# Decoder layer: the feed-forward stage joined to the one program per engine, its rows turned by VectorE and placed through DRAM

## The chip, the cores and the metric

One core of one Trainium2 chip runs the whole layer. The core's engines work side by side, each on its own instruction stream and ordered against the others by semaphores: TensorE (PE, its weight loads shown apart as PEld), VectorE (DVE), ScalarE (ACT), GpSimd (POOL), and SyncE (SP), which here only issues DMAs. The metric is the device time of one execution in microseconds (us), as the median of repeated runs.

## The reference

```python
def _L0_ffn_ref(x, W_g, W_u, W_d):
    def rms_norm(x, eps=EPS):                     # EPS = 1e-08
        mean, var = jnp.mean(x, -1, keepdims=True), jnp.var(x, -1, keepdims=True)
        return (x - mean) / jnp.sqrt(var + eps)
    def activation_quant(x):
        s = 127.0 / jnp.max(jnp.abs(x), axis=-1, keepdims=True)
        return jnp.clip(jnp.round(s * x), -128, 127) / s
    def ternary_matmul(x, w):
        return jnp.matmul(x, jnp.sign(w).T)
    xq = activation_quant(rms_norm(x))
    g = jax.nn.silu(ternary_matmul(xq, W_g))
    u = ternary_matmul(xq, W_u)
    return ternary_matmul(g * u, W_d)
x = _layernorm(x + _L0_attn_ref(x, W_K, W_Q, W_V, W_O), axis=-1)
x = _layernorm(x + _L0_xattn_ref(x, ctx, ctx, gamma), axis=-1)
x = _layernorm(x + _L0_ffn_ref(x, W_g, W_u, W_d), axis=-1)
```

x is 4 batches of 512 tokens by 512 features. Self-attention has 16 heads of 128, cross attention 8 heads of 64, the hidden width of the feed-forward stage is 2048. All is float32.

## The kernel before

**Stages.** Self-attention runs first, over 16 heads by 4 batches. Cross attention follows: its work is cut into 128 units, unit u being token tile u % 4 of head (u // 4) % 8 of batch u // 32. In each unit PE transposes the softmax rows of unit u+2, makes the scores of unit u+10, and multiplies values by probabilities for unit u, in three passes over high and low halves (L1163 to L1190). DVE takes the row maximum of unit u+10 (`tile_max`, L1285) and the low half of unit u+2 (`turned_lo`, L1292); `reciprocals` (L1296) stands at the third unit of each head; `beside` (L1327) puts norm work of the residual `acc` between. A score bank is used again only when ScalarE's exponential of the unit two before has read it (`scores_tile`, L1126), so DVE can lag the scores by one or two units. From unit 118 on there are no scores left to make.

**Both attention stages are one program per engine** (`decoder_layer`): each engine runs from one into the other with no barrier. The feed-forward stage `ffn` is another block behind it: every engine branches there when all of the first block is done.

**The feed-forward stage** goes through the 4 batches in order, with the 2048 hidden rows of each in 16 tiles. A tile is: 4 bf16 matmuls of 512 columns for the gate and 4 for the up half (`gate_up`, L1573), DVE's scaling of the gate bank by the quantisation step of each token (L1681), silu on ACT (L1641), DVE's product (`product`, L1670), ACT's high half (`hi`, L1635), GpSimd's low half (`split_lo`, L1526), and 8 matmuls into the four output banks (`down`, L1585). PE issues `gate_up` of tile t+2 ahead of `down` of tile t. `gate_up` of t+2 waits for the product of tile t, since it takes over its banks; `down` of t waits for the low half of t. Silu outputs, products and their halves have two buffers each.

**What is written out at a batch's edge.** The tokens must lie along the free dimension for `gate_up`. So the quantised rows `xq` are transposed by PE with an identity (`turn_x`, L1555: 16 transposes) and copied out by ACT (L1620), and the steps are spread over partitions by 4 matmuls (`spread_steps`, L1564) and another ACT copy (L1625). For the first batch this stands ahead of everything in the stage. For later ones `turn_x` and `spread_steps` stand around `down` of tile 14, and after tile 15 DVE adds the four output tiles to `acc` (L1710) before it starts the next batch's tile 0; PE starts a batch with `gate_up` of tiles 0, 1 and 2 and only then its first `down`.

**Normalising and quantising the next batch** is DVE work put between the scaling and the product of a tile, in blocks of four token tiles: at tile 5 the statistics, at 6 the apply of the second layer norm, at 8 and 9 the same for the norm of the quantiser, at 10 the maximum, at 11 the scaling, at 12 rounding and spread. For batch 0 the same work stands in the last 32 units of cross attention (`beside` with `norm_beside`, L217 to L230), one instruction a unit, and its rounding (L1461) and spread (L1468) behind them. The 16 DMAs that load the down weights `wdT` stand at the start of the stage (L1512).

## Time and profile before

| | |
|---|---|
| median of 3 runs | 1473.32 us (1471.43 to 1474.5) |
| the profiled execution | 1472.45 us, its span 1470.5 us |
| PE busy | 1426.1 us (97%) |
| PE weight loads | 1144.6 us (78%) |
| DVE busy | 1079.6 us (73%) |
| ACT busy | 716.7 us (49%) |
| POOL busy | 623.5 us (42%) |
| mean granted TensorE clock | 0.992 |

The span is from the first to the last instruction; the rest of the execution's time, 1.95 us, lies around it. Ends of matmuls are modelled and overlap the next start, so PE's busy share is not its share of peak; distances between starts are what to read. Idle time of an engine is told with what ended it.

### The profile page before, as it was taken

What the parts mean: (1) busy time and instruction counts of PE and PEld (TensorE: products, weight loads), DVE (VectorE), ACT (ScalarE), POOL (GpSimd) and SP (SyncE); (2) the same over time, 40 slices, a digit from 0 to 9 for tenths busy, and PEclk for the clock granted to TensorE, in tenths of its full rate; (3) what the DMA queues carried; (4) which work ended last, traced back from release to release, by engine and by line L of the source; (5) the groups of instructions that cost most, each with busy time, mean ns of one, the idle gap of its engine ahead of it and who ended that gap; (6) DMA issues with size and microseconds to landing.
All of it is one profiled execution on the core that took longest, in us unless ns stands there. A gap on an engine that the chain in (4) does not pass through costs nothing. (4 is left out here: it accounts for less than half of the span.)

```text
span 1470.5 us, 23708 instructions
## 1 busy us (share of the span) xinstructions
PE 1426.1 (97%) x6988; PEld 1144.6 (78%) x7008; DVE 1079.6 (73%) x2339; ACT 716.7 (49%) x1535; POOL 623.5 (42%) x492
## 2 busy tenths in 40 slices
PE   7999999999999999999999999979999989999996
PEld 6788888888888888888888888858888865556554
DVE  4667676767676767677777777788988896796854
ACT  3444444444444454544453535447888864333332
POOL 1334435244344353443433433545656543343432
PEclk9999999999999999999999999989999999999999
DMA  7466666666666666666665666855557613000000
GB/s 192 138 179 178 189 160 189 186 170 175 178 178 189 160 183 173 180 181 176 175 193 160 178 170 184 209 159 144 134 131 188 162 46 113 2 29 29 0 29 29
DMA packets 205035, 213.98 MB, mean 146 GB/s; under 512 B 98752, under 2 KB 172480, under 8 KB 204992
## 3 DMA queue, kind: packets, MB, share of 16 engines
q1 hardware_dynamic: 203840, 212.93, 52.7%
q10 hardware_dynamic: 1152, 0.52, 0.2%
q8 instruction: 21, 0.34, 0.1%
q14 instruction: 22, 0.18, 0.0%
HBM read 125.83 MB, written 79.69 MB: 140 GB/s over the span
## 5 line engine op out<-in xcount | busy, mean ns | idle before, releaser
L664 ACT ACTIVATE probs<-probs,neg_max 128x128 f32<-128x128 f32 (+3 forms) x256 | 142.5, 557 | 357.4 <-DVE neg_max L793 349.8
L475 POOL TENSOR_TENSOR v_lo<-placed,v_hi 128x512 fp32r<-128x512 f32 x63 | 81.9, 1299 | 349.9 <-ACT v_hi L670 349.9
L477 POOL TENSOR_TENSOR pT_lo<-placed,pT_hi 128x1280 fp32r<-128x1280 f32 x63 | 186.5, 2960 | 0.0
L853 DVE SCALAR_TENSOR_TENSOR acc<-bank,prob_recip,acc 128x512 f32<-128x512 f32 x256 | 174.8, 745 | 6.3 <-PE bank L557 1.4
L1526 POOL TENSOR_TENSOR prod_lo<-prod,prod_hi 128x512 fp32r<-128x512 f32 x64 | 85.2, 1331 | 139.3 <-ACT prod_hi L1635 139.3
L1078 POOL TENSOR_SCALAR xprobs<-xprobs,xprob_recip 128x512 f32<-128x512 f32 x128 | 87.4, 703 | 85.9 <-DVE xprob_recip L1296 85.9
L793 DVE CUSTOM_DVE_ANT_0 probs<-bank,mask 128x128 f32<-128x128 f32 (+3 forms) x256 | 117.2, 481 | 8.3
L768 DVE TENSOR_TENSOR qT_lo<-bank,qT_hi 128x512 fp32r<-128x512 f32 x64 | 44.2, 691 | 104.7 <-ACT qT_hi L652 104.7
L805 DVE STREAM_TRANSPOSE turned<-probs 128x256 f32<-128x256 f32 (+1 forms) x384 | 114.0, 363 | 0.0
L1585 PE MATMUL bank<-wdT_f32r,prod_hi 128*128 128x512 f32 x256 | 110.0, 430 | 2.7 <-POOL prod_lo L1526 2.1
L1225 ACT ACTIVATE xprobs<-bank,xneg_max 128x512 f32<-128x512 f32 x128 | 88.9, 695 | 37.9 <-DVE xneg_max L1285 36.6
L557 PE MATMUL bank<-woT_hi,zT_hi 128*128 128x512 f32 x248 | 97.4, 393 | 3.2 <-DVE zT_lo L768 3.2
L1585 PE MATMUL bank<-wdT_f32r,prod_lo 128*128 128x512 f32 x256 | 100.4, 392 | 0.0
L557 PE MATMUL bank<-woT_hi,zT_lo 128*128 128x512 f32 x248 | 97.1, 392 | 0.0
L557 PE MATMUL bank<-woT_lo,zT_hi 128*128 128x512 f32 x248 | 97.0, 391 | 0.0
L1292 DVE TENSOR_TENSOR xpT_lo<-bank,xpT_hi 128x512 fp32r<-128x512 f32 x128 | 87.7, 686 | 11.5 <-ACT xpT_hi L1230 10.4
L768 DVE TENSOR_TENSOR zT_lo<-bank,zT_hi 128x512 fp32r<-128x512 f32 x62 | 42.9, 692 | 69.5 <-ACT zT_hi L652 69.5
L1137 PE MATMUL bank<-cp,xs 128*128 128x512 f32 x256 | 91.6, 442 | 2.1 <-ACT xprobs L1225 1.5
L1635 ACT CAST prod_hi<-prod 128x512 fp32r<-128x512 f32 x64 | 39.6, 619 | 108.0 <-DVE prod L1670 105.3
L1285 DVE TENSOR_REDUCE xneg_max<-bank 128x1 f32<-128x512 f32 x128 | 86.9, 681 | 5.3 <-PE bank L1137 4.8
L815 DVE STREAM_TRANSPOSE turned<-bank 128x512 f32<-128x512 f32 x64 | 45.9, 717 | 55.6 <-PE bank L519 51.9
L544 PE MATMUL bank<-pT_lo,v_hi 128*128 128x512 f32 (+3 forms) x256 | 83.0, 324 | 0.0
(159 smaller groups left out, 3824.1 us busy)
## 6 DMA issues: line engine op xcount, KB each, us to landing
turned_scratch<-turned SPq DMA_DIRECT2D x64, 896.0 KB, 3.8
placed<-turned_scratch SPq DMA_DIRECT2D x252, 224.0 KB, 4.2
cp<-context_halves SPq DMA_DIRECT2D x64, 256.0 KB, 4.0
context_halves<-ctx_halves SPq DMA_DIRECT2D x16, 512.0 KB, 4.9
xs<-rows_pair SPq DMA_DIRECT2D x60, 128.0 KB, 3.7
acc<-in_x_dram SPq DMA_DIRECT2D x16, 256.0 KB, 5.2
rows<-in_L_attn_W_V_dram SPq DMA_DIRECT2D x64, 64.0 KB, 2.4
rows<-in_L_attn_W_O_dram SPq DMA_DIRECT2D x64, 64.0 KB, 2.8
```

Of the source, the lines that this page charges most:

```text
L477: nc.gpsimd.tensor_tensor(pT[par][1][:], landed_probs(landing), pT[par][0][:].bitcast(F32), ALU.subtract).then_inc(p_lo, 1)
L557: last_mm = nc.tensor.matmul(s_bank[t][:], zT[second][zp][:, t * P:(t + 1) * P], wT["wo"][wp][:], start=(n == 0), stop=(n == 2))
L664: nc.scalar.activation(probs[:, cols], probs[:, cols], ACT.Exp, bias=low[:, par, t:t + 1], scale=-1.0, accum_out=total[:, par, t:t + 1]).t ...
L768: nc.vector.tensor_tensor(parts[1][:], bank[:], parts[0][:].bitcast(F32), ALU.subtract).then_inc(done, 1)
L793: nc.vector.tensor_tensor_reduce(out=probs[:, s_at[t]:s_at[t] + n], in0=s_bank[t][:, 0:n], in1=k.mask[:, S - n:S], scale=-SCALE, scalar=3. ...
L805: last = nc.vector.transpose(turned[:, :, 0:PCOLS].rearrange("p c (n s) -> p n c s", s=R)[:, first:first + step * (n - 1) + 1:step], probs ...
L853: nc.vector.scalar_tensor_tensor(out=acc[:, b * NT + t, :], in0=s_bank[t][:], scalar=recip[:, b, t:t + 1], in1=acc[:, b * NT + t, :], op0= ...
L1078: nc.gpsimd.tensor_scalar(probs[q][:, t, :], probs[q][:, t, :], recip[:, q, t:t + 1], 1.0, ALU.mult, ALU.mult).then_inc(probs_ready, 1)
L1137: last = nc.tensor.matmul(bank_of(v)[:], xs[h % 2][:, t * P:(t + 1) * P], cp[h % 2][:, p, :], start=(p == 0), stop=(p == 1))
L1225: nc.scalar.activation(probs[q][:, t, :], bank_of(v)[:], ACT.Exp, bias=negmax[:, q, t:t + 1], accum_out=total[:, q, t:t + 1]).then_inc(exp ...
L1292: nc.vector.tensor_tensor(pT[1][:, jt, :], pt_bank[jt][:], pT[0][:, jt, :].bitcast(F32), ALU.subtract).then_inc(pt_lo, 1)
L1585: last = nc.tensor.matmul(y_bank[n][:], pT[i][p][:, n * P:(n + 1) * P], wdT[:, t * D:(t + 1) * D], start=(t == 0 and p == 0), stop=(t == N ...
```

## The change

The feed-forward stage becomes a third part of the one program per engine: no block, no branch, no loops over batches. Its tiles are numbered 0 to 63 and run on over the change of batch: `gate_up` of a new batch's first tiles stands between the last `down`s of the old one.

PE no longer turns rows. DVE transposes 32x32 blocks of `xq` (`turn_tile`) and of the steps (`turn_steps`), SP writes them to DRAM (`send`) and reads them back with the blocks in their places (`land`): 2 DMAs out, 4 in for the rows, 1 in that spreads the steps over all partitions. Two copies of the turned rows and the steps are held. The halves of the product have four buffers instead of two.

DVE's norm and quantiser work for batch 0 now starts one batch earlier in cross attention and goes on over 57 units, in three units of every four. For the later batches it stands at tiles 0 to 10, and the third norm at tiles 11 to 14 of the next batch; the adding of a batch's output stands behind the product of the next batch's tile 0. SP loads three quarters of `wdT` during the last units of cross attention, as its buffers come free. ScalarE runs one silu on a single column right behind its last exponential, and with it the load of silu's table.

```diff
+            if is_item(b, h, 1, 1):
+                quant.clear_steps(pool)
+            if is_item(b, h, QUANT_FROM, 2):
+                norm_gpsimd(nc, pool, quant.norm2, k.minus_half, 0)
+            if is_item(b, h, QUANT_FROM, 6):
+                norm_gpsimd(nc, pool, quant.norm_q, k.minus_half, 0)
...
+                if u + S_AHEAD - 1 == UNITS:
+                    nc.scalar.activation(k.unused[:, 14:15], k.ones[:, 0:1], ACT.Silu)
...
-            if b == B - 2:
+            v = (b - QUANT_FROM) * XH * NT + u
+            if v % NT == 2:
                 return
-
-            if u == 0:
+            n = v // NT * (NT - 1) + min(v % NT, 2)
+            if n == 0:
                 dve.wait_ge(z_added, PAIRS + 1)
                 dve.wait_ge(signs.kept, H * 48 + 1)
                 dve.wait_ge(source.halves_kept, H * 16)
-            tiles = norm_tiles(acc, 0)
-            if u < N2_UNITS:
-                norm_beside(nc, dve, k, quant.norm2, tiles, tiles, LN_EPS, 0, u, first=True)
-            elif u < NQ_UNITS:
-                if u == N2_UNITS:
-                    dve.wait_ge(quant.norm2.done, 1)
-                norm_beside(nc, dve, k, quant.norm_q, tiles, [quant.xhat[:, t, :] for t in range(NT)], FFN_EPS, 0,
-                            u - N2_UNITS, first=True)
-            elif u < AMAX_UNITS:
-                quant.tile_amax(dve, u - NQ_UNITS)
-            elif u == AMAX_UNITS:
+            quantise_beside(dve, n)
...
+        def quantise_beside(dve, n):
+
+            for norm, at, eps, stage in ((quant.norm2, 0, LN_EPS, quant.normed), (quant.norm_q, NQ_AT, FFN_EPS, quant.hat)):
+                if 0 <= n - at < NT:
+                    quant.stats(dve, norm, 0, n - at)
+                if n - at == NT:
+                    norm_var(nc, dve, k, norm, eps, 0)
+                if 0 <= n - at - GAP < NT:
+                    quant.apply(dve, norm, stage, 0, n - at - GAP)
+            if 0 <= n - AMAX_AT < NT:
+                quant.tile_amax(dve, 0, n - AMAX_AT)
+            if n == LEVELS_AT:
                 quant.levels(dve, 0)
-            elif u == AMAX_UNITS + 1:
-                quant.scale_up(dve, 0, True)
+            if 0 <= n - SCALE_AT < NT:
+                quant.scale_tile(dve, 0, n - SCALE_AT)
+            if 0 <= n - ROUND_AT < NT:
+                quant.round_tile(dve, 0, n - ROUND_AT)
+            if n == TURN_AT:
+                quant.turn_steps(dve, 0)
+            if 0 <= n - TURN_AT < NT:
+                quant.turn_tile(dve, 0, n - TURN_AT)
...
-        quant.quantise(dve, 0, True)
-        quant.spread_out(dve, 0, True)
...
+    def turn_steps(self, dve, b):
+        self.nc.vector.transpose(self.steps_turned[:], self.steps[b % 2][:]).then_inc(self.step_turn, 1)
+    def turn_tile(self, dve, b, t):
+        if t == 0:
+            dve.wait_ge(self.xq_ready, b + 1)
+        last = self.nc.vector.transpose(self.turned[:, :, :, t, :].rearrange("p g c r -> p c g r"),
+                                        self.xq[:, t, :].rearrange("p (g r c) -> p c g r", g=self.E, c=NC))
+        if t == NT - 1:
+            last.then_inc(self.x_turn, 1)
+    def send(self, sp, b):
+        sp.wait_ge(self.step_turn, b + 1)
+        sp.dma_start(self.step_scratch, self.steps_turned[:]).then_inc(self.written, 16)
+        sp.wait_ge(self.x_turn, b + 1)
+        sp.dma_start(self.x_scratch, self.turned[:].rearrange("p g c t r -> p g (c t r)")).then_inc(self.written, 16)
+        sp.wait_ge(self.written, (b + 1) * 32)
+    def land(self, sp, b):
+        for g in range(self.E):
+            sp.dma_start(self.xqT[b % 2][g * self.R:(g + 1) * self.R, :, :, :].rearrange("r a c x -> r a (c x)"),
+                         self.x_scratch[:, g, :].rearrange("(a r) x -> r a x", a=self.E)).then_inc(self.xqt_landed, 16)
+        sp.dma_start(self.row_step[b % 2][:].rearrange("p (a x) -> p a x", a=self.E),
+                     self.step_scratch.rearrange("(a r) x -> a (r x)", a=self.E)[:, 0:P][None, :, :].to_broadcast([P, self.E, P])
+                     ).then_inc(self.row_landed, 16)
...
+        def load_down(q):
+            sp.wait_ge(end.pt_full, end.item_turned(NT + q))
+            for t in range(4 * q, 4 * q + 4):
+                sp.dma_start(wdT[:, t * D:(t + 1) * D].bitcast(F32), signs.d[:, t * D:(t + 1) * D]).then_inc(wd_loaded[q], 16)
+        for q in range(3):
+            load_down(q)
+        quant.send(sp, 0)
+        quant.land(sp, 0)
+        load_down(3)
+        for b in range(B):
+            if b + 1 < B:
+                quant.send(sp, b + 1)
+                if b > 0:
+                    sp.wait_ge(gate_ready, b * NHT)
+                quant.land(sp, b + 1)
...
+        def gate_up(n):
+            b, t = divmod(n, NHT)
+            if t == 0:
+                pe.wait_ge(quant.xqt_landed, (b + 1) * 16 * E)
+            if n == 0:
+                pe.wait_ge(end.z_scaled, end.pairs + 1)
+                pe.wait_ge(end.exp_done, end.scored)
+            if n == 1:
+                pe.wait_ge(end.z_added, end.pairs + 1)
+            if n >= 2:
+                pe.wait_ge(prod_ready, n - 1)
+                    last = nc.tensor.matmul(to[:].rearrange("p (a x) -> p a x", a=E), w[:, c, t * P:(t + 1) * P],
+                                            quant.xqT[b % 2][:, :, c, :], start=(c == 0), stop=(c == NC - 1))
...
+        def down(n):
+            b, t = divmod(n, NHT)
+            pe.wait_ge(p_lo, n + 1)
+            if b == 0 and t % 4 == 0:
+                pe.wait_ge(wd_loaded[t // 4], 16 * 4)
+            for y in range(NT):
+                if t == 0 and b > 0:
+                    pe.wait_ge(y_added, (b - 1) * NT + y + 1)
...
+            if n >= 4:
+                wait_down(act, n - 4)
+            nc.scalar.copy(pT[n % 4][0][:], prod[n % 2][:]).then_inc(p_hi, 1)
...
+        def quantise_beside(b, t):
+            normed_tiles(quant.normed, quant.norm2, LN_EPS, b, t)
+            normed_tiles(quant.hat, quant.norm_q, FFN_EPS, b, t - 3)
+            if t == 6:
+                for x in range(2):
+                    quant.tile_amax(dve, b, x)
+            if t == 7:
+                for x in range(2, NT):
+                    quant.tile_amax(dve, b, x)
+                quant.levels(dve, b)
+            if t == 8:
+                for x in range(NT):
+                    quant.scale_tile(dve, b, x)
+                quant.turn_steps(dve, b)
+            if t == 9:
+                for x in range(NT):
+                    quant.round_tile(dve, b, x)
+                quant.turn_tile(dve, b, 0)
+            if t == 10:
+                for x in range(1, NT):
+                    quant.turn_tile(dve, b, x)
+        def norm3_beside(b, t):
...
+        for n in range(TILES):
+            b, t = divmod(n, NHT)
+            if t == 0:
+                dve.wait_ge(quant.row_landed, 16 * (b + 1))
+            dve.wait_ge(gu_full, n + 1)
+            nc.vector.tensor_tensor(gate[n % 2][:], g_bank[n % 2][:], quant.row_step[b % 2][:], ALU.mult).then_inc(gate_ready, 1)
+            if b + 1 < B:
+                quantise_beside(b + 1, t)
+            if b > 0:
+                norm3_beside(b - 1, t)
+            product(n)
+            if b > 0 and t == 0:
+                add_outputs(b - 1)
+        add_outputs(B - 1)
...
```

**VectorE, the first units of batch 2 of cross attention.** `xneg_max` is the row maximum of a unit, `xpT_lo` the low half of a transposed one, `val_lo` that of the next values. Before:

```order
L1265 TENSOR_TENSOR val_lo<-bank,val_hi 128x4x2x64
L1285 TENSOR_REDUCE xneg_max<-bank 128x1
L1292 TENSOR_TENSOR xpT_lo<-bank,xpT_hi 128x512
L1285 TENSOR_REDUCE xneg_max<-bank 128x1
L1292 TENSOR_TENSOR xpT_lo<-bank,xpT_hi 128x512
L1067 TENSOR_SCALAR acc<-acc,norm_mean_var,norm_rstd 128x512
L1285 TENSOR_REDUCE xneg_max<-bank 128x1
L1292 TENSOR_TENSOR xpT_lo<-bank,xpT_hi 128x512
L1296 RECIPROCAL xprob_recip<-xprob_sum 128x4
L1285 TENSOR_REDUCE xneg_max<-bank 128x1
L1292 TENSOR_TENSOR xpT_lo<-bank,xpT_hi 128x512
L1285 TENSOR_REDUCE xneg_max<-bank 128x1
```

and after:

```order
L1283 TENSOR_TENSOR val_lo<-bank,val_hi 128x4x2x64
L1303 TENSOR_REDUCE xneg_max<-bank 128x1
L1310 TENSOR_TENSOR xpT_lo<-bank,xpT_hi 128x512
L217 BN_STATS norm_stats<-acc 128x6
L1303 TENSOR_REDUCE xneg_max<-bank 128x1
L1310 TENSOR_TENSOR xpT_lo<-bank,xpT_hi 128x512
L1081 TENSOR_SCALAR acc<-acc,norm_mean_var,norm_rstd 128x512
L217 BN_STATS norm_stats<-acc 128x6
L1303 TENSOR_REDUCE xneg_max<-bank 128x1
L1310 TENSOR_TENSOR xpT_lo<-bank,xpT_hi 128x512
L1314 RECIPROCAL xprob_recip<-xprob_sum 128x4
L1303 TENSOR_REDUCE xneg_max<-bank 128x1
```

Three statistics of the second norm now stand in the first head, at its first, second and fourth unit.

**VectorE, from the last units of cross attention into the first tile of the feed-forward stage.** Before, from the last maximum of `xhat` on:

```order
L1430 TENSOR_REDUCE amax<-xhat 128x1
L1292 TENSOR_TENSOR xpT_lo<-bank,xpT_hi 128x512
L1441 TENSOR_SCALAR quant_step_next<-amax 128x4
L1442 RECIPROCAL steps_per_unit<-amax 128x4
L1444 TENSOR_SCALAR steps_per_unit<-steps_per_unit 128x4
L1292 TENSOR_TENSOR xpT_lo<-bank,xpT_hi 128x512
L1452 TENSOR_SCALAR scaled<-xhat,steps_per_unit 128x512 x4
L1292 TENSOR_TENSOR xpT_lo<-bank,xpT_hi 128x512 x2
L1461 TENSOR_SCALAR xq<-scaled 128x512 x4
L1468 TENSOR_SCALAR spread_step<-ones,quant_step_next 128x128 x4
L1380 SCALAR_TENSOR_TENSOR acc<-bank,gamma,acc 128x512
L1773 UNCONDITIONAL_BRANCH
```

and after:

```order
L1314 RECIPROCAL xprob_recip<-xprob_sum 128x4
L1310 TENSOR_TENSOR xpT_lo<-bank,xpT_hi 128x512
L1511 STREAM_TRANSPOSE x_turned<-xq 128x4x4x32
L1310 TENSOR_TENSOR xpT_lo<-bank,xpT_hi 128x512
L1511 STREAM_TRANSPOSE x_turned<-xq 128x4x4x32
L1310 TENSOR_TENSOR xpT_lo<-bank,xpT_hi 128x512 x5
L1405 SCALAR_TENSOR_TENSOR acc<-bank,gamma,acc 128x512
L1734 TENSOR_TENSOR gate_112<-bank,row_step_55 128x512
L217 BN_STATS norm_stats<-acc 128x6 x3
L1663 TENSOR_TENSOR prod_116<-bank,silu_114 128x4x4x32
L1734 TENSOR_TENSOR gate_113<-bank,row_step_55 128x512
```

Maximum, levels, scaling, rounding and spread are gone from here; two of the four turns of `xq` stand between the last units, and tile 0's product has three statistics of batch 1 ahead of it.

**VectorE, from the last tile of a batch to the next batch's first.** `gate` and `prod` are the scaling and the product of a tile. Before:

```order
L1681 TENSOR_TENSOR gate_5981<-bank,row_step 128x512
L1670 TENSOR_TENSOR prod_5985<-bank,silu_5983 128x512
L1710 SCALAR_TENSOR_TENSOR acc<-bank,quant_step_now,acc 128x512 x4
L1717 UNCONDITIONAL_BRANCH
L1717 ISA
L1675 REGISTER_ALU
L1676 COPY quant_step_now<-quant_step_next 128x4
L1680 ISA
L1681 TENSOR_TENSOR gate_5980<-bank,row_step 128x512
L1670 TENSOR_TENSOR prod_5984<-bank,silu_5982 128x512
L1680 REGISTER_ALU
L1681 TENSOR_TENSOR gate_5981<-bank,row_step 128x512
```

and after:

```order
L1663 TENSOR_TENSOR prod_117<-bank,silu_115 128x4x4x32
L1734 TENSOR_TENSOR gate_112<-bank,row_step_56 128x512
L217 BN_STATS norm_stats<-acc 128x6 x3
L1663 TENSOR_TENSOR prod_116<-bank,silu_114 128x4x4x32
L1670 SCALAR_TENSOR_TENSOR acc<-bank,quant_steps,acc 128x512 x4
L1734 TENSOR_TENSOR gate_113<-bank,row_step_56 128x512
L217 BN_STATS norm_stats<-acc 128x6
L196 BN_AGGR norm_mean_var<-norm_stats 128x2 x4
L199 TENSOR_SCALAR norm_var_eps<-norm_mean_var 128x4
L1663 TENSOR_TENSOR prod_117<-bank,silu_115 128x4x4x32
L1734 TENSOR_TENSOR gate_112<-bank,row_step_56 128x512
```

The four additions to `acc` have moved behind the next batch's first product, and the statistics of the batch after it stand in its tiles 0 and 1.

## Rows read from the trace of the kernel before

**Rows 1.** Windows: start:end, length, busy PE, PEld, DVE, ACT, POOL; clock, DMA share, GB/s.
```profile
1159.10:1195.60 36.50, 35.88 (x193) 28.25 (x190) 35.28 (x71) 29.08 (x69) 23.24 (x29) 1.00 0.41 102
1195.60:1209.60 14.00, 12.59 (x69) 9.49 (x67) 13.51 (x30) 7.11 (x14) 4.75 (x7) 1.00 0.01 1
1209.60:1215.40 5.80, 2.19 (x24) 1.90 (x24) 1.78 (x8) 2.59 (x4) 0.00 (x0) 1.00 0.42 132
1215.40:1459.80 244.40, 237.91 (x1076) 145.11 (x1096) 170.02 (x310) 86.50 (x138) 94.25 (x73) 1.00 0.08 27
```

**Rows 2.** Timeline where the stages meet: start, length, engine, line, out<-in, idle before.
```profile
1205.56 1.67 DVE L1452 TENSOR_SCALAR scaled<-xhat,steps_per_unit 128x512 f32<-128x512 f32 x4
...
1215.32 1.28 ACT L1641 ACT_TABLE_LOAD   x1
...
1215.42 0.56 PEld L1573 LDWEIGHTS bank<-xqT,wgT 128*128 128x128 bf16 x4 [0.93 <-issue]
...
1217.45 0.69 DVE L1681 TENSOR_TENSOR gate<-bank,row_step 128x512 f32<-128x512 f32 x1 [5.50 <-PE bank L1573]
...
1221.59 0.50 PE L1585 MATMUL bank<-wdT_f32r,prod_hi 128*128 128x512 f32 x1
```

**Rows 3.** Timeline of PE weight loads, two tiles of the last batch.
```profile
1444.43 0.55 PEld L1573 LDWEIGHTS bank<-xqT,wgT 128*128 128x128 bf16 x4 [0.27 <-issue]
...
1448.01 0.55 PEld L1573 LDWEIGHTS bank<-xqT,wgT 128*128 128x128 bf16 x4 [0.27 <-issue]
```

**Rows 4.** Timeline of the last tiles.
```profile
1449.96 0.69 DVE L1681 TENSOR_TENSOR gate<-bank,row_step 128x512 f32<-128x512 f32 x1 [1.50 <-PE bank L1573]
...
1452.77 1.28 POOL L1526 TENSOR_TENSOR prod_lo<-prod,prod_hi 128x512 fp32r<-128x512 f32 x1 [2.30 <-ACT prod_hi L1635]
...
1457.68 0.50 PE L1585 MATMUL bank<-wdT_f32r,prod_hi 128*128 128x512 f32 x1 [0.53 <-POOL prod_lo L1526]
```

**Rows 5.** Timeline from batch 0 to batch 1 of the feed-forward stage.
```profile
1271.45 0.93 PEld L1555 LDWEIGHTS bank<-ident,xq 128*128 128x128 bf16 x16 [0.27 <-issue]
...
1275.89 2.73 DVE L1710 SCALAR_TENSOR_TENSOR acc<-bank,quant_step_now,acc 128x512 f32<-128x512 f32 x4 [4.00 <-PE bank L1585]
...
1276.99 0.55 PEld L1573 LDWEIGHTS bank<-xqT,wgT 128*128 128x128 bf16 x4 [0.26 <-issue]
...
1281.06 0.55 PEld L1573 LDWEIGHTS bank<-xqT,wgT 128*128 128x128 bf16 x4 [0.94 <-DVE prod L1670]
```

**Rows 6.** Timeline of VectorE inside batch 0 of that stage.
```profile
1246.55 0.38 DVE L197 BATCH_NORM_AGGREGATE normq_mean_var<-normq_stats 128x2 f32<-128x6 f32 x4
...
1256.19 2.68 DVE L1452 TENSOR_SCALAR scaled<-xhat,steps_per_unit 128x512 f32<-128x512 f32 x4
```

**Rows 7.** Timeline of PE, two units of batch 2 of cross attention.
```profile
1126.86 0.71 PE L1137 MATMUL bank<-cp,xs 128*128 128x512 f32 x2
...
1128.45 0.71 PE L1137 MATMUL bank<-cp,xs 128*128 128x512 f32 x2
```

**Rows 8.** Timeline of VectorE in batch 3 of cross attention.
```profile
1181.45 0.69 DVE L219 BATCH_NORM_STATS2 normq_stats<-acc 128x6 f32<-128x512 f32 x1
...
1183.24 0.69 DVE L219 BATCH_NORM_STATS2 normq_stats<-acc 128x6 f32<-128x512 f32 x1
```

**Rows 9.** Groups by shape: line, operation xcount | busy us, mean ns | idle before.
```profile
L781 DVE STREAM_TRANSPOSE wk_turned<-rows 128x512 f32<-128x512 f32 x16 | 17.7, 1106 | 0.9 <-DMA rows<-in_L_attn_W_K_dram 0.9
...
L781 DVE STREAM_TRANSPOSE wo_turned<-rows 128x512 f32<-128x512 f32 x16 | 11.3, 706 | 0.0
```

**Rows 10.** Timeline of one exchange through DRAM in self-attention.
```profile
34.27 0.35 SPq L352 DMA_DIRECT2D turned_scratch<-turned  x1
...
44.11 0.62 ACT L670 CAST v_hi<-placed 128x512 fp32r<-128x512 f32 x1 [3.01 <-DMA placed<-turned_scratch]
```

**Rows 11.** Windows around an idle PE, as rows 1.
```profile
977.30:980.20 2.90, 0.00 (x0) 0.00 (x0) 2.90 (x6) 0.00 (x0) 0.00 (x0) 0.84 0.00 0
980.20:985.50 5.30, 5.25 (x12) 4.13 (x13) 4.13 (x7) 2.62 (x7) 1.28 (x1) 0.50 0.00 0
```

487 lines of the change are left out of this document (198 added, 289 removed).

## The prediction

> **What bounds the kernel now.** I read the page's shares first, then the windows by stage, then the timeline where the stages meet and where batches meet. TensorE is busy for 97% of the span, so only two things can move the time: stretches in which it waits, and work that it need not do. The windows [rows 1] show the two places that the change touches. Where the stages meet, between the last product of cross attention (1209.6) and the first `gate_up` (1215.4), PE is busy for 2.19 of 5.80 us. The feed-forward stage itself runs 244.40 us from there to its last `down`. The reader is to see in [rows 3] that a tile takes 3.58 us from start to start when nothing is late, the same in nearly all tiles: 64 of them are 229.1 us. So 15.3 us of the stage are not tiles in flow. [Rows 5] say where: batch 0 takes 1276.99 - 1215.42 = 61.6 us for 57.3 of tiles. Of these 4.3 us, 0.93 are the 16 transposes and about as much the spread of the steps (1.9 in sum), 1.0 is the start (below), and the rest, 1.4, is PE waiting for VectorE at tiles 11 to 13. Batches 1 and 2 have the same. The last batch has neither turning nor blocks of norm work and loses only its start and its end, 2.0 to 2.4 us.
>
> Cross attention just before is not PE's alone. Its unit takes PE 1.59 to 1.60 us from score to score [rows 7], but in batch 3, where VectorE has one more instruction in each unit, the same instruction comes back only after 1.79 us [rows 8]: three instructions at 0.60 each. VectorE is busy for 35.28 of 36.50 us there and for 13.51 of the 14.00 us behind [rows 1]. From the score of unit 106 to that of 127 are 21 units, 34.0 us with the values' transposes; 36.5 are taken. So batch 3 loses some 2.6 us to VectorE, and the last units lose more: four scalings in a row hold it for 1.67 us [rows 2] while PE needs low halves.
>
> **The feed-forward stage, term by term.**
> - Tiles: 64 x 3.58 = 229.1 us, as before. The matmuls read the turned rows in four pieces of 128 instead of one of 512; I cost that at nothing, and PE's own rate would show it: 512 more matmuls with 0.01 us each would be 5 us, the upper bound; below nothing it can't go.
> - Transposes and spread are gone from PE: 3 x 1.9 = 5.7 us saved.
> - Start: the first scaling begins 2.03 us behind the first `gate_up` [rows 2]. Then 0.69 scaling, three statistics at 0.60, 0.69 product: 5.3. From the product's end to the low half's start are 0.73 us, and 1.28 for the half [rows 4]: 7.3. `down` of tile 0 could start after three `gate_up`s, 5.2; it is 2.2 late. Before it came at 6.17 [rows 2], 1.0 late.
> - Change of batch: let T be the end of the old batch's last `down`. The additions start 1.1 us before it and take 2.73 [rows 5], so VectorE is free at T+1.6. Tile 1's scaling (0.69), one statistic, aggregation (0.38 [rows 6] and some 0.3 for what follows it) and product end at T+4.2; PE wants that product at T+3.6 and its low half at T+6.0, and gets them 0.65 and then 0.25 later. That is 0.9 at two edges; at the third there is no norm work, 0.3. Sum 2.1 us. Queued behind the waiting additions is just tile 1's scaling. Before, each edge lost 0.94 at the third `gate_up` [rows 5] and some 0.4 more.
> - Blocks beside the tiles: scaling and product take 1.2 of 3.58 us, so 2.4 are free, and a product may be up to 3.9 us behind its scaling before PE feels it. A block of four scalings costs 2.68 us [rows 6] where GpSimd works at the same time, and 1.67 alone [rows 2]. Spread over tiles 0 to 10 most blocks are now 1.4 to 2.4 us. The long ones are tile 9 (2.5 and a turn) and tile 10 (three turns). I take 0.6 us a batch, 1.8; between none and the 1.4 a batch of now, 0 to 4.2.
> - A turn: VectorE's transpose of 128x512 float32 takes 706 ns where it reads in a row and 1106 ns where it reads every fourth element, 16 bytes apart [rows 9]. The new one reads bfloat16 every fourth, 8 bytes apart. I take 0.8, between the two, and keep both.
> - End: the last `down` waits for its low half as now [rows 4], 0.7.
>
> Sum: 229.1 + 2.2 + 2.1 + 1.8 + 0.7 = 235.9, that is 8.5 less than 244.4.
>
> The Trainium skill (SBUF — State Buffer, section "Door 1: The DMA port swizzle") says that memory is read in lines of 16 bytes and that a stride costs only when fewer than two reads fall in a line. The two rows agree, 706 against 1106 ns; by that rule bfloat16 at a stride of four has two reads a line and a turn would be 0.71, and the sum some 0.4 us lower.
>
> **Where the stages meet.** The new chain is: last turn of `xq`, write to DRAM, read back, `gate_up`.
> - Score of unit 127: 1195.6 now. VectorE's insertions go from every unit of batch 3 to three units of four over batches 2 and 3. Four units cost it 4 x 1.2 + 0.1 + 3 x 0.6 = 6.7 us where these are statistics, maxima or turns, against PE's 6.4, and nothing extra where they are applies. So 0.3 in each of five heads, and a collision or two with GpSimd, of 1.0 each as in [rows 6]. I take 0.8 lost in batch 2, where nothing was lost, and 0.8 left of the 2.6 in batch 3: 1194.6.
> - Last turn: the low half before it now ends 6.3 us behind that score; to this come two turns (1.6) and, on ScalarE, part of the table load of 1.28 [rows 2], less the maxima that are gone: 8.2 in sum, so 1202.8. The table load was under the first `gate_up` before and cost nothing; its cover now is GpSimd's normalising of the last head, which PE awaits anyway.
> - DRAM: in self-attention 9.8 us pass from the issue of the write to the first use of what has landed [rows 10], with 896 KB each way. Here it is 512 KB, but four `wdT` loads, 1 MB, stand ahead on SP. I take 9.7; 8 if the smaller size tells, 13 if the megabyte does: `gate_up` at 1212.5 (1210.5 to 1216). The spread steps come 0.4 us behind on SP and are needed 2 us later.
>
> Against 1215.4 that gains 2.9 us. Cross attention itself ends near 1207.5, so PE then waits about 5 us with nothing at all.
>
> **The clock.** After 2.9 us with no PE work the granted clock went to half, 0.50 for 5.3 us of matmuls [rows 11]. Where the stages meet it stayed at 1.00 over 5.80 us [rows 1], but with 24 short matmuls in them; these go. So I expect 1.2 GHz in the first tile. The first `gate_up` then takes 1.8 us longer; the second and third wait for the product anyway. Cost 1.8 us.
>
> The Trainium skill (TensorE: Matmul & The Clock Gate, section "HAM oscillation — how this bites in real kernels") says the same of matmuls that await a DMA: each long wait brings the slow clock back for the next burst. By it the sum is the one with 1.8; if the gap stayed short enough, the one without.
>
> **Sum.** 1472.45 - 8.5 - 2.9 + 1.8 = 1462.8 for the profiled execution. The median lies 0.9 above that execution, so 1463.7.
>
> **Rivals.**
> - *No slow clock, or an earlier landing.* For it: small matmuls kept the clock at the old place. Against: [rows 11]. 1463.7 - 1.8 = 1461.9, and up to 2 less with the landing at 1210.5: 1460.
> - *Turns at 1.1 us.* For it: the row with a stride of four elements is that slow. Tile 9's block is then 3.6 and tile 10's 3.3 us, VectorE comes late to tile 11, and 1.0 us more is lost in each of three batches; the last turn of batch 0 is 0.6 later. 1463.7 + 3.6 = 1467.3.
> - *The landing is late.* `wdT`, the spread of the steps in pieces of 512 bytes and the read-back crowd each other, and the first scaling waits until 1221 and not 1216. Then the stage starts 5 us later than forecast, 1469 to 1471: no change that can be told.
> - *Slower: VectorE binds cross attention from batch 2 on.* Put beside the units are 8 statistics (4.8 us), 8 applies and 8 scalings and roundings (about 7.5), 4 maxima (2.4), 4 turns (3.2), aggregation and levels (2.5): 20.4 us, of which the forecast charges PE some 3. If VectorE has no slack, all of it is paid: 17 more, 1481. It decides from about 57% paid (9.6 of 17). Against: VectorE needs 1.2 us of PE's 1.6 in a unit without insertion.
>
> **How the numbers follow.** Forecast 0.48, no slow clock or early 0.18, slow turns 0.18, late landing 0.09, slower 0.07. The measurement tells about 0.2%, 2.9 us, from no change, so faster means below 1470.4. Faster takes the first three and half of the fourth: 0.88; same 0.05; slower 0.07. The range goes from the early landing (1460) less the blocks' 1.8, 1458, to the slow turns with the late landing, 1470.
>
> **What would show it.** Right: no gap in PE between the last `down` of a batch and the next `gate_up`, and tiles at 3.58 around it; the first stretch of the stage at 0.5 of the clock; x_turned transposes near 0.8 us; the first `gate_up` released by a DMA at about 1212; batch 2 of cross attention longer by no more than 1 us. Wrong: PE waiting for `xpT_lo` in batch 2 by several us, tiles above 3.6 throughout, VectorE late at tiles 10 and 11, or a first scaling that waits for the steps.

## The result, and the profile after

The changed kernel takes 1465.23 us (median of 19 runs, 1462.11 to 1470.32), the kernel before 1473.09 us (19 runs). The ratio is 0.9951, 95% interval 0.9942 to 0.9960: 7.2 us less, give or take 1.3 (7.9 by the medians). The forecast was 1463.7, its range 1458 to 1470. The profiled execution took 1464.4 us with a span of 1462.6, against 1472.45 and 1470.5.

The first fence has the windows of the changed kernel: batch 2 of cross attention (first score of batch 2 to first score of batch 3), batch 3 (to the score of unit 127), then the gap where the stages meet, the first 4.6 us of the new stage, and the whole stage. The columns are those of [rows 1].

```profile
1085.50:1142.40 56.90, 54.95 (x308) 44.36 (x306) 53.69 (x103) 45.33 (x108) 34.22 (x42) 1.00 0.62 167
1142.40:1197.70 55.30, 52.30 (x291) 42.14 (x288) 53.17 (x99) 43.60 (x103) 31.48 (x39) 1.00 0.55 148
1211.20:1215.10 3.90, 0.02 (x1) 0.00 (x0) 0.75 (x1) 0.00 (x0) 0.00 (x0) 0.76 0.54 160
1215.10:1219.70 4.60, 4.54 (x11) 1.64 (x12) 0.39 (x1) 0.00 (x0) 0.00 (x0) 0.50 0.59 186
1215.10:1452.00 236.90, 233.56 (x1024) 141.57 (x1024) 173.29 (x320) 79.70 (x128) 93.85 (x73) 0.99 0.11 36
```

The same two batches in the kernel before:

```profile
1087.30:1142.00 54.70, 54.37 (x308) 44.18 (x305) 48.85 (x89) 45.87 (x109) 32.85 (x41) 1.00 0.65 174
1142.00:1195.60 53.60, 52.98 (x291) 42.38 (x288) 49.45 (x96) 43.03 (x102) 32.57 (x40) 1.00 0.52 133
```

The reader sees: batch 2 now takes 56.9 us and not 54.7, batch 3 takes 55.3 and not 53.6, with the same number of matmuls; VectorE's busy time has gone up by 4.8 and 3.7 us. The new stage takes 236.8 us from its first `gate_up` to the end of its last `down` (1451.93), where it took 244.4.

Where the stages meet, in the order of time: a turn, the write to DRAM, the reads back, the first `gate_up`, the first scaling, the first product and `down`. They answer to [rows 2].

```profile
1204.90 0.69 DVE L1511 STREAM_TRANSPOSE x_turned<-xq 128x512 bf16<-128x512 bf16 x1
1205.62 0.93 SPq L1521 DMA_DIRECT2D x_turned_scratch<-x_turned  x1
1210.92 1.74 SPq L1527 DMA_DIRECT2D xqT<-x_turned_scratch  x4
1212.71 0.43 SPq L1529 DMA_DIRECT2D row_step<-steps_scratch  x1
1215.16 1.89 PE L1622 MATMUL bank<-xqT,wgT 128*128 128x512 bf16 x4 [3.94 <-DMA xqT<-x_turned_scratch]
1219.31 0.69 DVE L1734 TENSOR_TENSOR gate<-bank,row_step 128x512 f32<-128x512 f32 x1 [7.30 <-DMA row_step<-steps_scratch]
1221.70 0.67 DVE L1663 TENSOR_TENSOR prod<-bank,silu 128x512 f32<-128x512 f32 x1
1224.43 0.50 PE L1635 MATMUL bank<-wdT_f32r,prod_hi 128*128 128x512 f32 x1
```

The first `gate_up` starts at 1215.16, as good as where it was (1215.42). The first scaling was ended by the landing of `row_step`, 6.6 us after its issue, 0.5 us later than the matmuls at half clock would have let it start.

So the profiled execution's 7.9 us of span are: 7.6 from the stage itself; 1.7 that were gained before batch 2's first score (1085.55 against 1087.29), where both kernels do the same (in the twelve other profiled executions below that score came between 1083.3 and 1086.9, so its place varies by more than this; with one trace of the kernel before it stays open whether it is all chance); and 1.5 lost between that score and the first `gate_up` (129.6 us against 128.1).

Why cross attention got slower shows in the timeline of VectorE and GpSimd around the levels:

```profile
1177.59 1.28 POOL L1119 TENSOR_TENSOR acc<-z_gamma,acc 128x512 f32<-128x512 f32 x1
1177.79 1.11 DVE L1478 TENSOR_SCALAR quant_steps<-amax 128x4 f32<-128x4 f32 x1
1178.83 1.29 POOL L1086 TENSOR_TENSOR rows_pair<-acc,rows_pair 128x512 fp32r<-128x512 f32 x1
1179.01 1.14 DVE L1481 TENSOR_SCALAR steps_per_unit<-steps_per_unit 128x4 f32<-128x4 f32 x1
1180.06 0.68 DVE L1303 TENSOR_REDUCE xneg_max<-bank 128x1 f32<-128x512 f32 x1
1181.60 0.72 PE L1153 MATMUL bank<-cp,xs 128*128 128x512 f32 x2 [1.39 <-ACT xprobs L1241]
```

Two instructions on 4 elements a partition take 1.11 and 1.14 us. Each ends within 0.03 us of the GpSimd instruction beside it (1178.87, 1180.12). The next row maximum is late, the exponential behind it too, and PE waits 1.39 us. In batches 2 and 3 there are six such meetings, 4.6 us beyond the lone durations; before there were three, 2.0 us. Most of the growth is in batch 3: in batch 2 the meetings cost 1.2 us, before 0.9. The Trainium skill (SBUF — State Buffer, section "Who interferes with whom") says that the two engines share one pair of ports as an exclusive lock: a `tensor_scalar` in a fast mode and a GpSimd instruction do not share it, whoever is second waits to the other's end. The rows agree, and show that a second one of 4 elements waits to that end as well; in which mode they ran no trace shows. A larger one has its own work left behind the wait: at 1107.60 one on 128x512 took 1.23 us and ended 0.28 behind GpSimd's.

### The profile page after: what moved, and what is told of

The parts are those of the page before. It is cut to its first block, busy times and chain, and to the rows that moved or that the text cites. A ratio compares the mean times of both kernels' runs of the same rounds, so it can differ in the third digit from the quotient of the medians.

```text
span 1462.6 us, 23299 instructions
## 1 busy us (share of the span) xinstructions
PE 1418.1 (97%) x6912; PEld 1137.6 (78%) x6912; DVE 1086.2 (74%) x2347; ACT 708.4 (48%) x1524; POOL 622.2 (43%) x492
## 4 chain that ended last, share of the span: by engine, by line
PE 84%; DVE 7%; DMA 3%; ACT 3%; issue 1%; SPq 1%; POOL 1%; ACTq 0%; POOLq 0%; DVEq 0%
PE bank L517 36%; PE bank L555 12%; PE bank L524 8%; PE bank L542 8%; PE bank L1635 7%; PE bank L1622 7%; PE bank L1199 3%; PE bank L1153 2%; PE bank L1168 2%; DVE xpT_lo L1310 1%; DMA xs<-rows_pair 1%; DVE xneg_max L1303 1%; ACT xprobs L1241 1%; DVE acc L851 1%; ACT xpT_hi L1246 1%
```

## The experiments

All are timed against the kernel before. Only large differences can be read from the medians (the intervals are 0.2 to 0.4% wide); the terms are read from the traces. "After again" is the unchanged control.

**The control.** No edit.

> The changed kernel as it is, once more beside the others, so that they have a neighbour on the same chip: 0.995 of the kernel before, some 1465 us. Both theories expect the same: turns of 0.69 us, first scaling 4.1 us behind the first gate_up, cross attention's tensor_scalars of 1.1 to 1.6 us at 1163 and 1178.

1464.9 us, ratio 0.9956 (0.9940 to 0.9972). First `gate_up` to last `down` 236.8 us again, first scaling 4.15 us behind the first `gate_up`, batches 2 and 3 of cross attention 56.9 and 55.4 us.

**Levels moved by one unit.** In the changed kernel:

```
-            if n == LEVELS_AT:
+            if n == LEVELS_AT + 1:
                 quant.levels(dve, 0)
```

> One edit in the changed kernel: in the last 64 units of cross attention the three small instructions of the levels move from unit 40, where GpSimd does its two tensor_tensors, to unit 41, in front of the first scaling. Nothing else moves, and VectorE has as much to do as before in those two units together. Theory A (a tensor_scalar waits for the end of a tensor_tensor of GpSimd): the two that took 1.11 and 1.14 us take 0.17 or up to 0.5, PE's stall of 1.6 us at 1180 goes, and cross attention from batch 2's first score to the last one takes 110.7 us and not 112.15; last turn and first gate_up with it, 1.4 us. Theory B (VectorE is full, and the stall would have come anyway): below 0.4 us.

The levels, and the windows of batch 3, of the gap and of the first tile:

```profile
1180.55 0.74 DVE L1478 TENSOR_SCALAR quant_steps<-amax 128x4 f32<-128x4 f32 x1
1181.40 0.17 DVE L1481 TENSOR_SCALAR steps_per_unit<-steps_per_unit 128x4 f32<-128x4 f32 x1
...
1143.50:1198.10 54.60, 52.34 (x291) 42.14 (x288) 52.09 (x99) 43.58 (x103) 31.55 (x39) 1.00 0.56 150
1211.60:1215.10 3.50, 0.02 (x1) 0.00 (x0) 0.75 (x1) 0.00 (x0) 0.00 (x0) 1.00 0.59 180
1215.10:1217.30 2.20, 2.14 (x8) 0.91 (x9) 0.00 (x0) 0.00 (x0) 0.00 (x0) 0.80 0.41 93
1217.30:1219.40 2.10, 2.10 (x6) 0.76 (x5) 0.01 (x1) 0.00 (x0) 0.00 (x0) 0.50 0.85 269
```

1464.29 us, ratio 0.9941 (0.9925 to 0.9958): by the medians no different from the control. In the trace one of the two stretched instructions is at 0.17 us again. The other still took 0.74: it met the end of GpSimd's second instruction, which came at 1181.26. So 1.3 of their 1.9 us are gone, with the same work for VectorE. Batch 3 fell from 55.3 or 55.4 to 54.6: 0.8 us, half of the 1.4 expected. So the meeting costs time, but not each microsecond of it reaches PE. This run also had the clock fall later: the first `gate_up` began at full speed, and the slow clock came once more after the idle time before the third. From the first `gate_up` to the last `down` it took 238.1 us and not 236.8, more than batch 3 had gained.

**Clear of GpSimd's tensor_tensors.** In the changed kernel:

```
-            if v % NT == 2:
+            if v not in SLOTS:
                 return
-            n = v // NT * (NT - 1) + min(v % NT, 2)
+            n = SLOTS.index(v)
...
+    SLOTS = [v for v in range(2 * XH * NT) if v % 8 not in (0, 2) or v >= 50]
```

> VectorE's inserted steps in batches 2 and 3 of cross attention leave out the units 0 and 2 of eight, and not 2 and 6: at unit 0 of eight GpSimd does its two tensor_tensors of 1.29 us. From unit 50 on no unit is left out, so that the last turn comes one unit earlier. Theory A (a tensor_scalar of VectorE that meets such a tensor_tensor waits for its end; the levels and two scalings did, 3.1 us of the 3.7 that cross attention lost against the kernel before): these are back at 0.17 and 0.54 us, the score of unit 127 comes 2 us earlier against the first score of batch 2 (94.7 to 92.7), the last turn 3 us, and the time is 2.5 to 3.5 us below the changed kernel, some 1462. Theory B (VectorE is simply full: where three or four units in a row carry an insertion, PE loses it whatever stands there): the stalls only move, the gain is below 1 us.

```profile
1083.30:1140.80 57.50, 54.78 (x306) 44.21 (x305) 53.65 (x103) 45.73 (x108) 34.34 (x42) 1.00 0.62 165
1140.80:1193.30 52.50, 51.70 (x290) 41.97 (x289) 49.88 (x99) 43.29 (x103) 31.70 (x39) 1.00 0.58 156
```

1462.77 us, ratio 0.9937 (0.9917 to 0.9957). Batch 3 takes 52.5 us, 2.8 less than in the changed kernel and 1.1 less than before; VectorE is busy 3.3 us less for the same instructions. That is theory A. Batch 2 went the other way, 57.5 for 56.9: there four insertions in a row now stand before the values' low half, and the meetings in it cost 1.2 us as they did. That is nearer to theory B. Both batches together: 110.0 us for 112.15. A meeting costs, and so does a row of insertions without a free unit.

**The steps first.** In the changed kernel, on SP (`send_steps` and `land_steps` are the two DMAs of the steps, taken out of `send` and `land` for batch 0):

```
-        for q in range(3):
-            load_down(q)
+        load_down(0)
+        load_down(1)
+        quant.send_steps(sp, 0)
+        sp.wait_ge(quant.written, 16)
+        quant.land_steps(sp, 0)
+        load_down(2)
         quant.send(sp, 0)
```

> Only SP's order changes: the 16 KB of turned steps are written to DRAM and read back ahead of the third quarter of wdT, and no longer behind xqT. Theory A (the landing of row_step, not the first gate_up, held the first scaling in the changed kernel: it began 4.15 us behind the first gate_up, whose eight matmuls had ended at 3.6): the first scaling comes 0.4 to 0.5 us earlier against the first gate_up, and the time is 0.4 us below that of the changed kernel, some 1464.8. Theory B (the row was there in time): nothing moves. By either it is too little for the medians; the trace decides, by what releases the first scaling.

```profile
1205.59 3.42 SPq L1578 DMA_DIRECT2D wdT_f32r<-sign_d_kept  x4
1209.05 0.43 SPq L1526 DMA_DIRECT2D x_turned_scratch<-x_turned  x1
1215.24 1.75 SPq L1532 DMA_DIRECT2D xqT<-x_turned_scratch  x4
...
1223.21 0.69 DVE L1748 TENSOR_TENSOR gate<-bank,row_step 128x512 f32<-128x512 f32 x1 [9.66 <-PE bank L1636]
```

1468.17 us, ratio 0.9966 (0.9953 to 0.9980): if anything slower than the changed kernel, which neither theory said; the first `gate_up` came 132.7 us behind batch 2's first score and not 129.6. The first scaling does follow the matmuls now, 3.70 us behind the first `gate_up` at 1219.51 and not 4.15, and the stage takes 236.3 us: theory A. But SP waited for the steps' write (until 1205.15) and only then issued four 256 KB loads, so `xq` went out 1.9 us behind its last turn, and its write took 6.2 us behind that megabyte. A step moved on a queue moves what stands behind it.

**Matmuls in the gap.** In the changed kernel, ahead of the first `gate_up` (its waits for banks moved up with it):

```
+        for _ in range(16):
+            nc.tensor.matmul(g_bank[0][:], gT[:, 0, 0:P], gT[:, 0, 0:S], start=True, stop=True)
         gate_up(0)
```

> Adds work that the result does not use: 16 bfloat16 matmuls of 128x512 between the last product of cross attention and the first gate_up, into the bank that gate_up then overwrites. The granted clock should stay at 1.00 over the first tile. Theory B (the prediction's step: half the clock costs 1.8 us): 1.8 us below the changed kernel, 1463.4. Theory A (the steps land 4.1 us behind the first gate_up whatever the clock is): the first gate_up ends 1.7 us earlier, but the first scaling does not move, and the time falls by 0 to 0.4 us.

```profile
1211.50:1215.70 4.20, 3.40 (x15) 1.37 (x14) 0.75 (x1) 0.00 (x0) 0.00 (x0) 1.00 0.48 149
1215.70:1218.00 2.30, 2.27 (x11) 1.09 (x12) 0.00 (x0) 0.00 (x0) 0.00 (x0) 1.00 0.43 104
1220.00:1222.00 2.00, 0.00 (x0) 0.00 (x0) 2.00 (x4) 0.63 (x1) 0.00 (x0) 1.00 0.59 227
1224.00:1226.00 2.00, 2.00 (x7) 0.70 (x5) 1.42 (x7) 0.61 (x2) 1.90 (x2) 0.50 0.00 0
...
1219.87 0.69 DVE L1735 TENSOR_TENSOR gate<-bank,row_step 128x512 f32<-128x512 f32 x1 [7.60 <-DMA row_step<-steps_scratch]
```

1467.9 us, ratio 0.9967 (0.9955 to 0.9980): no gain, if anything a loss. As theory A has it, the first tile ran at full clock and the first scaling still came 4.14 us behind, with the landing. And worse: PE, done with two `gate_up`s early, now idled 3.64 us for the first product, and the slow clock came behind that idle time. The stage takes 238.0 us.

**Both.** The last two edits together.

> Both edits before together. Theory A: now the first scaling follows the first gate_up at full clock, 2.0 us behind its start as in the kernel before, against 4.15 now: 2.1 us below the changed kernel, 1463.1, five times what either gives alone. Theory B (the clock alone counts): 1.8 us below it, the same as the run with the clock alone.

1466.82 us, ratio 0.9962 (0.9949 to 0.9974). Not settled by this run, since `xq` landed late as in the run with the steps first (first `gate_up` at 1218.59): the added matmuls ended at 1215.0, PE idled 3.5 us behind them, and the clock was at 0.50 from 1218.6 to 1221.2. The first scaling came 3.31 us behind. The stage took 235.9.

**The write with nothing ahead of it.** In the changed kernel, on SP:

```
-        for q in range(3):
-            load_down(q)
+        load_down(0)
+        quant.send_steps(sp, 0)
+        sp.wait_ge(quant.written, 16)
+        quant.land_steps(sp, 0)
         quant.send(sp, 0)
         quant.land(sp, 0)
-        load_down(3)
+        for q in range(1, 4):
+            load_down(q)
```

> SP's order once more: after the first quarter of wdT the steps are written and read back, then xq is written and read back, and the other three quarters of wdT follow behind. No wdT is under way when xq goes out. Theory A (the 1 MB ahead lengthened the write: 5.3 us from its issue to the first read, where self-attention's took less): the write takes 4 us, the first gate_up comes 1.3 us earlier than in the changed kernel (8.3 us behind the last turn, not 9.6), and the first scaling follows the matmuls, 3.7 us behind at half clock: 1.7 us below the changed kernel. Theory B (trip time is latency, whatever else is under way): 9.6 stays, gain 0.4.

```profile
1205.67 0.33 SPq L1526 DMA_DIRECT2D x_turned_scratch<-x_turned  x1
1208.25 1.74 SPq L1532 DMA_DIRECT2D xqT<-x_turned_scratch  x4
...
1211.30:1212.50 1.20, 0.01 (x1) 0.01 (x1) 0.75 (x1) 0.00 (x0) 0.00 (x0) 1.00 0.99 278
1212.50:1216.00 3.50, 3.50 (x16) 1.48 (x16) 1.50 (x3) 0.63 (x1) 0.00 (x0) 1.00 0.97 338
```

1459.49 us, ratio 0.9920 (0.9902 to 0.9939), 5.4 us below the control of the same chip. From the write's issue to the first read are 2.58 us, where the changed kernel had 5.30; from the last turn's end to the first `gate_up` 6.9 and not 9.6. That is theory A, and twice its size. PE's gap is 1.2 us, the clock stays at 1.00, the first scaling comes 2.0 us behind, the stage takes 234.6 us. Against the run with the steps first, in time there too but at half clock, 236.3, that is 1.7 us for the clock. The Trainium skill (DMA: Bandwidth & Descriptors, section "Queues, rings and completion order") says that a DMA engine consumes the descriptors of one ring in order; a write behind a megabyte then waits for it. The trace agrees: 5.3 and 6.2 us behind it, 2.6 without. No run put the two on different queues, so how much of the delay is the queue's order and how much the load on the DMA engines stays open.

**Early turns.** clear_slots and the SP order of steps_wd, with the steps' DMA ahead of the first `load_down`, and

```
-    GAP = 2 * NT + 1
+    GAP = 7
...
-            if is_item(b, h, QUANT_FROM, 2):
+            if is_item(b, h, QUANT_FROM, 1):
                 norm_gpsimd(nc, pool, quant.norm2, k.minus_half, 0)
-            if is_item(b, h, QUANT_FROM, 6):
+            if is_item(b, h, QUANT_FROM, 5):
                 norm_gpsimd(nc, pool, quant.norm_q, k.minus_half, 0)
```

> clear_slots and the SP order of steps_wd, with 7 places and not 9 between a norm's statistics and its application, and GpSimd's rstd one head earlier: the last turn moves from unit 55 to 51 of the last 64 insertions, 6 us earlier, near 1193.5 where clear_slots has 1200.0. Theory A (the seam is a chain last turn, DRAM, gate_up, so the turns' place sets it): the rows land some 2 us before PE's last product of cross attention (1206.8), gate_up follows it with no gap at full clock, and the first scaling 2.03 us behind: against clear_slots 3.4 (gap) and 1.8 (clock) and 0.5 (steps) less, 5.7 us, so 1457 by medians where that had 1462.8. Theory B (VectorE is full in batch 3, and steps pressed together there cost PE as much as the seam gives): above 1460.

```profile
1194.92 0.69 DVE L1512 STREAM_TRANSPOSE x_turned<-xq 128x512 bf16<-128x512 bf16 x1
1208.44 0.39 PE L1200 MATMUL bank<-xpT_hi,val_lo 128*128 128x512 f32 x1
1208.67 1.04 PE L1636 MATMUL bank<-xqT,wgT 128*128 128x512 bf16 x4
1210.68 0.69 DVE L1748 TENSOR_TENSOR gate<-bank,row_step 128x512 f32<-128x512 f32 x1 [1.06 <-PE bank L1636]
```

1457.05 us, ratio 0.9903 (0.9885 to 0.9921), 7.9 us below the control. The last turn ends at 1195.6, as PE starts its last scores, `gate_up` follows the last product of cross attention 0.23 us behind, and batches 2 and 3 take 109.8 us, no more than in clear_slots. Theory A.

**Norm work a tile later.** In the changed kernel, every step of `normed_tiles`, `quantise_beside`, `norm3_beside` and GpSimd's rstd moves from tile t to t + 1:

```
-            if t == 0:
+            if t == 1:
                 for x in range(3):
                     quant.stats(dve, norm, b, x)
-            if t == 1:
+            if t == 2:
                 quant.stats(dve, norm, b, 3)
                 norm_var(nc, dve, k, norm, eps, b)
```

> The norm work of the feed-forward stage starts one tile later (no statistics between the scaling and the product of a batch's tile 0; everything behind it moves by one tile, norm3's too). By the prediction's terms (three statistics stand 1.9 us before the first product; an edge loses 0.9 because of tile 1's norm steps): the first product comes 1.2 us earlier (its silu then sets it), down of tile 0 with it, and the edges into batches 1 and 2 lose 0.4 and not 1.06 us, as the edge into batch 3, which has no norm work, does: 1.2 + 1.3 = 2.5 us below the changed kernel. Rival: the additions alone set the edges (1.06 stays), the start is held by the slow clock and not by the product: below 0.5 us.

1463.01 us, ratio 0.9945 (0.9926 to 0.9964). The first `down` comes 8.51 us behind the first `gate_up` and not 9.27, but the edges into batches 1 and 2 lose 1.4 and 1.4 us and not 1.06 and 1.06. The stage is 236.7, as it was: the start gained 0.8 as expected (1.2), but the edges, expected to gain 1.3, lost 0.6, and the rival (1.06 stays) did not hold either. The median lies 1.9 us below the control, which the stage does not explain. The three statistics went from a place where VectorE was idle (ahead of the additions) to one where it was late (behind them).

**Edges.** early_turns, with the norm work a tile later but for the statistics of the second norm, which stand where VectorE has time:

```
+            if 0 <= t <= 2:
+                for x in range(upto[t - 1] if t else 0, upto[t]):
+                    quant.stats(dve, norm, b, x)
+            if t == 2:
+                norm_var(nc, dve, k, norm, eps, b)
...
+            normed_tiles(quant.normed, quant.norm2, LN_EPS, b, t, (1, 3, 4) if b == 1 else (3, 4, 4))
+            normed_tiles(quant.hat, quant.norm_q, FFN_EPS, b, t - 3, (0, 3, 4))
```

> early_turns, and of the norm work in the feed-forward stage: one statistic and not three in batch 0's tile 0 (the rest in tiles 1 and 2), three in tile 0 of batches 1 and 2 as now, one in tile 1, the aggregation in tile 2, everything behind one tile later. stats_behind showed that three statistics behind the additions cost more (edges 1.39 us), so theory A is: the edge is scaling, what stands between, product behind the additions; one statistic fits under the silu (0.7 us), the aggregation does not. Edges 0.4 to 0.6 us instead of 1.06 and 1.08, first down 1.0 us earlier (6.1 instead of 7.13 behind the first gate_up): 2.0 us below early_turns, 1455. Theory B: the additions alone set the edge, 1.06 stays, gain only the 1.0 of the start.

```profile
1267.45 2.73 DVE L1684 SCALAR_TENSOR_TENSOR acc<-bank,quant_steps,acc 128x512 f32<-128x512 f32 x4 [0.89 <-PE bank L1649]
1270.69 0.68 DVE L217 BATCH_NORM_STATS2 norm_stats<-acc 128x6 f32<-128x512 f32 x1
1271.48 0.69 DVE L1677 TENSOR_TENSOR prod<-bank,silu 128x512 f32<-128x512 f32 x1
...
1206.80:1439.20 232.40, 230.88 (x1025) 141.03 (x1024) 176.57 (x321) 79.59 (x128) 92.42 (x73) 1.00 0.10 36
```

1452.29 us, ratio 0.9873 (0.9853 to 0.9892). All three edges lose 0.4 us, the first `down` comes 6.15 us behind, the stage takes 232.4 us, 3.2 above its 64 tiles of 3.58. This is the fastest kernel here, 1.3% below the one before. Theory A, by the trace: the stage is 2.2 us shorter than in early_turns, where 2.0 were expected. The medians lie 4.8 apart, of few runs and on two chips.

**Clear of the values.** early_edges with other slots:

```
-    SLOTS = [v for v in range(2 * XH * NT) if v % 8 not in (0, 2) or v >= 50]
+    SLOTS = [v for v in range(2 * XH * NT) if v % 8 not in ((2, 7) if v < 24 else (0, 2, 7) if v < 32 else (0, 2)) or v >= 50]
```

> early_edges, and in the first 32 of the 64 units the steps leave out unit 7 of eight, the one ahead of the values' low half, instead of unit 0 (statistics do not mind GpSimd; from unit 24 on both are left out for the scalings). PE waited 2.1 us in three places for that low half. Theory A: 1.5 us of the 2.1 go, the last turn comes a unit later and still lands in time: 1.5 us below early_edges. Theory B (the low half is late because ScalarE's copy for it is, or VectorE is full before it): nothing, or 1 us more where the statistics at unit 0 of eight are now followed by four steps in six units.

1454.07 us, ratio 0.9879 (0.9862 to 0.9897): no gain. PE's waits for the values' low half fell from 2.1 to 1.3 us, its waits for scores' exponentials rose from 1.0 to 1.9. Theory B: in batch 2 the insertions cost about the same wherever they stand. It takes 57.5, 57.6, 57.3 and 57.7 us in clear_slots, early_turns, early_edges and here, though in the last three a single meeting is left in it, of 0.7 or 0.8 us.

**Two halves.** In the changed kernel:

```
-            if n >= 4:
-                wait_down(act, n - 4)
+            if n >= 2:
+                wait_down(act, n - 2)
```

with `pT[n % 2]` for `pT[n % 4]`.

> One edit in the changed kernel: two pairs of buffers for the product's high and low half instead of four; ScalarE's copy waits for down of two tiles back. Theory A (the four buffers give VectorE the slack that hides its blocks, which is why the term of 1.8 us for blocks came out as 0): tiles 9 to 12 of batches 0 to 2 take more than 3.58 us again, 0.5 to 1.4 us a batch, and the stage 1.5 to 4 us longer than 236.8. Theory B (the spread over tiles 0 to 10 did it, since a product may be 3.9 us behind its scaling whatever buffers follow): tiles stay at 3.58, the stage within 0.3 us of 236.8.

1464.51 us, ratio 0.9947 (0.9930 to 0.9964). From tile 3 on every tile but those at the edges takes 3.58 us, 9 to 12 too: theory B. The stage took 238.0 us only because the clock fell as in levels_moved (the first four starts lie some 2.2, 5.2 and 5.2 us apart in both).

## Why the prediction was right, and where it was not

The time was right: 1464.4 us for the profiled execution where the sum gave 1462.8, and the median inside the range. But the sum held because misses met, which is luck. Step by step:

- **Tiles, 229.1, and the four pieces at nothing:** right. Tiles start 3.58 us apart everywhere but at the start and the edges.
- **Transposes and spread, 5.7 us:** gone, as forecast; the edges have no matmul but the tiles' own.
- **A turn, 0.8, between 0.71 and 1.11:** the low end. It takes 0.69 us (all 16 between 0.667 and 0.711), and the rival of slow turns is out. The Trainium skill (SBUF — State Buffer, section "Door 1: The DMA port swizzle") asks for at least two reads in a line of 16 bytes. The estimate of 0.71 that the prediction worked out by it is nearer than its 0.8; the trace agrees.
- **Start, 2.2:** right where its conditions hold: `down` of tile 0 was put at 7.3 us (the 2.2 makes it 7.4), and is at 7.1 in steps_wd. In the changed kernel 0.5 us came on top, because `row_step` landed last. The sentence "the spread steps come 0.4 us behind on SP and are needed 2 us later" failed: the order on SP says when a DMA is issued, and this one, with four 256 KB loads behind it, landed 6.6 us after its issue where the median of the four is 4.9. In steps_first, again with four loads behind it, it took 6.2, in steps_wd, with none, 5.1. Those loads stand behind it on the queue, so this is not the delay that the write had, and its cause was not tested.
- **Edges, 2.1:** 2.5 (1.06, 1.06 and 0.4), by the mechanism described, as early_edges confirms.
- **Blocks, 1.8:** nothing. This term was mis-sized: no tile but those at a start or an edge is late. two_halves shows that it is not the four buffers. That leaves the spread over more tiles, which no run tested by itself.
- **Clock, 1.8:** the size is right, 1.7 between steps_first and steps_wd. That it comes off when PE is kept busy was wrong for this kernel (warm): the late steps covered it, and the idle time moved behind the tile.
- **Score of unit 127, 1.0 earlier:** the step that failed. From batch 2's first score it came 3.9 us later than before (112.15 against 108.3), 4.9 beyond the forecast. "A collision or two with GpSimd, of 1.0 each" was the right mechanism, sized too small: six, 4.6 us, against three and 2.0 before. levels_moved and clear_slots show that; clear_slots gains 2.8 us in batch 3. The 2.2 us of batch 2 are of another kind, as its meetings grew by 0.3 alone. PE waited there 1.2 us for exponentials and 0.8 for the values' low half, before 0.2 in all, and neither other slots (clear_slots, clear_val) nor a shorter gap gave that back. That VectorE has no room there fits this, but no run took the insertions out. The rival that VectorE binds cross attention was priced at 17 us above the forecast; 4.9 is over a quarter of it.
- **Last turn 8.2 us behind that score:** 7.9. **DRAM, 9.7:** 9.6 in sum, but made otherwise: 6.9 without the megabyte ahead, 2.7 for it. The smaller size and the megabyte were put as alternatives (8 or 13). The megabyte is shown; that the rest is shorter than self-attention's 9.8 for the size alone is not.

What met: the first `gate_up` came 2.7 us later than forecast (4.9 from cross attention, less the 1.7 before batch 2 and 0.4 in the last turn and the trip), and the stage with its clock was 0.9 shorter (236.8 for 237.7: no blocks, against it the edges and the steps). That is 1.8 in sum; the execution lies 1.6 above the forecast.

## What to carry to other kernels

When an engine's small steps are strewn between another engine's units, place them by what the third engine does there: a `tensor_scalar` of a few elements can cost nearly as much as the GpSimd instruction it meets. When a transfer is put on the path where there was none, what is issued ahead of it and behind it on its queue belongs to its price; here the change had that transfer behind a megabyte that nobody needed for some 45 us (tile 8's `down`), and putting the rows and the steps first was worth more than half of what the whole change gained. And a wait that hides another (the late steps and the slow clock) gives little back until both are gone.

## What the runs showed of the hardware

- After nearly the same idle time, the granted clock fell at different moments. In the changed kernel PE did nothing for 3.9 us, and the first two `gate_up`s had 0.50. In levels_moved and two_halves, after 3.5 and 3.6 us, the next 2.1 to 2.2 us had 0.80 and 0.82, the following ones 0.50, and the slow clock came once more after the idle time before the first product. The stage then takes 238.0 us and not 236.8. In the control, after 3.6 us, it was 0.50 from the first matmul on, as in the changed kernel. So the length of the idle time does not decide between the two, and what does was not found. Whether executions of one kernel differ by it is not shown: the two traces of the changed kernel agree.
- An instruction on 128x4 elements took 0.17 us alone and 1.11 us beside a GpSimd `tensor_tensor`; one on 128x512 took 0.54 alone and up to 1.63 (the changed kernel).
- A turn of 128x512 bfloat16 read at a stride of four elements took 0.69 us, no more than a float32 one read in a row [rows 9].
